# LoRA products of a feed-forward kernel by quarters of 128 tokens, with head and remainder stacked in one stationary operand

## The edit

The LoRA products are made for quarters of a block: 4 sequences, 64 ranks, 128 tokens. The 128 rows or columns of the stationary operand that 8 sequences filled now hold two things for 4 sequences. For A*x they hold gate and up (the products stay three, hi*hi, hi*lo, lo*hi). For A_down they hold head and remainder, so that two products, against the head and against the remainder of the activations, give t in two halves of the PSUM rows. For B the rows of adapters are gathered twice, the stationary operand has head and remainder stacked along the contraction, and t has its own stacked to match. The remainder times the remainder, which was left out before, is now part of some of these sums. Tiles move (expert bias, identity and B_down now share storage with others), so B_down of the second block is gathered and split later (step 9 in place of step 2), and the head and remainder of the expert bias are made in the second block.

```diff
+QT = P
+QB = BT // QT
+QS = QT // SEQ
+HALF = QS * RANK
+BD_SPLIT = (2, 9)
+A_QUARTERS = (2, 3, 0, 1)
...
-                act_copy(b_s[s][0][:, :, :], b_raw[s][:, :, :]).then_inc(gu_hi, 1)
+                for k in range(2):
+                    last = act_copy(b_s[s][rows_of(k), :, k, :], b_raw[s][rows_of(k), :, :])
+                last.then_inc(gu_hi, 1)
...
-                sub(b_s[s][1][:, :, :], b_raw[s][:, :, :], b_s[s][0][:, :, :]).then_inc(gu_lo, 1)
+                for k in range(2):
+                    last = sub(b_s[s][rows_of(1 - k), :, k, :], b_raw[s][rows_of(k), :, :], b_s[s][rows_of(k), :, k, :])
+                last.then_inc(gu_lo, 1)
...
+            def a_x_quarter(blk, q, first):
+                out = aux_ps[:, quarter(q)]
                 for c in range(HC):
-                    last = three(out[:, g * GT:(g + 1) * GT],
-                                 both(agu_s, ALLP, m * HC + c, slice(g * P, (g + 1) * P)),
-                                 both(x_s[blk], ALLP, c, slice(g * GT, (g + 1) * GT)),
-                                 start=(c == 0), stop=(c == HC - 1))
+                    at = slice(c * P, (c + 1) * P)
+                    last = three(out, [agu_s[k][:, q, at] for k in range(2)], [x_s[blk][:, k, c, quarter(q)] for k in range(2)],
+                                 start=(first and c == 0), stop=(c == HC - 1))
                 return last
...
             def b_a_x(m, s, out):
-                for g in range(GB):
-                    cols = slice(g * GT, (g + 1) * GT)
-                    last = three(out[:, cols], both(b_s[s], ALLP, g, slice(m * P, (m + 1) * P)), both(t_s[m], ALLP, cols),
-                                 stop=(g == GB - 1))
+                for q in range(QB):
+                    for k in range(2):
+                        last = pe.matmul(out[:, quarter(q)], b_s[s][:, q // 2, q % 2, m * P:(m + 1) * P], t_s[m][:, k, quarter(q)],
+                                         start=False, stop=(q == QB - 1 and k == 1), skip_group_check=True)
                 return last
...
             def down_step(st):
-                for g in range(GB):
-                    cols = slice(g * GT, (g + 1) * GT)
-                    three(td_ps[:, cols], both(ad_s[s], ALLP, slice(g * P, (g + 1) * P)), both(act_s[s], ALLP, cols),
-                          start=first and g == 0).then_inc(td_done, 1)
+                for q in range(QB):
+                    for k in range(2):
+                        last = pe.matmul(td_ps[:, quarter(q)], ad_s[s][:, q, :], act_s[s][:, k, quarter(q)],
+                                         start=(first and q == 0 and k == 0), stop=False, skip_group_check=True)
+                last.then_inc(td_done, 1)
...
-            def b_down(part, groups):
+            def b_down(part, quarters):
-                    for g in groups:
-                        cols = slice(g * GT, (g + 1) * GT)
-                        last = three(down_ps[h][:, cols], both(bd_s, ALLP, g, slice(h * P, (h + 1) * P)), both(t_s[2], ALLP, cols),
-                                     stop=True)
+                    at = slice(h * P, (h + 1) * P)
+                    for q in quarters:
+                        last = three(down_ps[h][:, quarter(q)], [bd_s[k][:, q, at] for k in range(2)],
+                                     [t_s[2][:, k, quarter(q)] for k in range(2)], stop=True)
```

More of the change, by code:

```diff
@@ L43 @@
 BB = BT // SEQ
+QT = P
+QB = BT // QT
+QS = QT // SEQ
+HALF = QS * RANK
 GROUPS = BLOCKS * GB
+ROW_COLS = GROUPS + TOKENS // P
 TC = BT // P
@@ L150, in build @@
         b_raw = [sb(f"b_raw{s}", [P, GB, GU]) for s in range(2)]
-        bd_raw = sb("bd_raw", [P, GB, H])
         a_raw = sb("a_raw", [P, BATCH, A_ROW])
-        x_s = [[sb(f"x_{k}{b}", [P, HC, BT], F32R) for k in ("hi", "lo")] for b in range(BLOCKS)]
+        x_s = [sb(f"x_s{b}", [P, 2, HC, BT], F32R) for b in range(BLOCKS)]
         w_s = [[sb(f"w_{k}{s}", [P, HC * GU + H], F32R) for k in ("hi", "lo")] for s in range(2)]
[L156 to L163, removed]
+        b_s = [sb(f"b_s{s}", [P, GB, 2, GU], F32R) for s in range(2)]
+        ad_s = [sb(f"ad_s{s}", [P, QB, 2 * HALF], F32R) for s in range(2)]
+        bd_s = [sb(f"bd_{k}", [P, QB, H], F32R) for k in ("hi", "lo")]
+        agu_s = [sb(f"agu_{k}", [P, QB, HC * P], F32R) for k in ("hi", "lo")]
+        t_s = [sb(f"t{m}", [P, 2, BT], F32R) for m in range(3)]
+        act_s = [sb(f"act_s{s}", [P, 2, BT], F32R) for s in range(2)]
         silu = sb("silu", [P, BT])
         act_f = sb("act_f", [P, BT])
+        t_f = (silu, act_f)
         down = sb("down", [P, HC, BT])
+        bd_raw = down
         logits = sb("logits", [P, TC, E])
@@ L174, in build @@
         wsum = sb("wsum", [P, BT])
[L176 to L180, removed]
+        ebias = wsum
+        mask = sb("mask", [P, QT + P])
+        block_diag = mask[:, 0:QT]
+        ident = mask[:, QT:QT + P]
+        ident_r = agu_s[0][:, 1, 0:P]
         ones = sb("ones", [2 * E, P], F32R)
@@ L183, in build @@
         rbias = sb("rbias", [1, E])
-        ebias_hi = sb("ebias_hi", [2 * E, H], F32R)
-        ebias_lo = sb("ebias_lo", [E, H], F32R)
+        ebias_hi = agu_s[0][:, 0, :]
+        ebias_lo = agu_s[1][0:E, 0, :]
         lane_sb = sb("lane_sb", [P, 1], I32)
-        rows_sb = sb("rows_sb", [P, GROUPS], I32)
+        rows_sb = sb("rows_sb", [P, ROW_COLS], I32)
         adapter_sb = sb("adapter_sb", [1, BATCH], I32)
-        idx_base = sb("idx_base", [P, GROUPS], I32)
+        idx_base = sb("idx_base", [P, ROW_COLS], I32)
         two_chunks = sb("two_chunks", [P, GB], I32)
@@ L366, in _, with gather_b_down @@
             pool.wait_ge(idx_ready, 2)
+            def gather_b_down(blk):
+                for q in range(QB):
+                    col = GROUPS + blk * QB + q
+                    pool.indirect_dma_start(bd_raw[:, q, :], None, b_down_tab[:, :],
+                                            bass.IndirectOffsetOnAxis(ap=idx_base[:, col:col + 1], axis=0)).then_inc(bd_loaded, 16)
             def body(st):
                 gather_b(st)
-                if st.known == 1:
-                    if st.blk:
-                        pool.wait_ge(bd_lo, st.blk)
-                    for g in range(GB):
-                        col = st.blk * GB + g
-                        pool.indirect_dma_start(bd_raw[:, g, :], None, b_down_tab[:, :],
-                                                bass.IndirectOffsetOnAxis(ap=idx_base[:, col:col + 1], axis=0)).then_inc(bd_loaded, 16)
+                if st.blk == 0 and st.known == 1:
+                    gather_b_down(0)
                 if st.blk and st.known == 4:
@@ L386, in body @@
                         nc.gpsimd.tensor_tensor(x_raw[:, h, :], x_raw[:, h, :], down[:, h, :], ALU.add).then_inc(added_p, 1)
+                    pool.wait_ge(added_p, HC)
+                    gather_b_down(1)
             for blk in range(BLOCKS):
@@ L400, in a_down_of, with a_gu_of, agu_at, ad_at @@
         def a_down_of(blk, j):
[L402 to L410, removed]
+            at = a_raw[:, blk * BB:(blk + 1) * BB, bass.ds(A_GU + j * RANK, RANK)]
+            return at.rearrange("p (q b) r -> p q b r", b=QS)
+        def a_gu_of(blk, q):
+            at = a_raw[:, blk * BB + q * QS:blk * BB + (q + 1) * QS, 0:A_GU]
+            return at.rearrange("p b (n r) -> p n b r", r=RANK)
+        def agu_at(k, q):
+            return agu_s[k][:, q, :].rearrange("p (n b r) -> p n b r", b=QS, r=RANK)
+        def ad_at(s, k):
+            return ad_s[s][:, :, k * HALF:(k + 1) * HALF].rearrange("p q (b r) -> p q b r", r=RANK)
+        def rows_of(k):
+            return slice(k * HALF, (k + 1) * HALF)
+        def quarter(q):
+            return slice(q * QT, (q + 1) * QT)
         def by_chunk(bank):
@@ L434, in split_agu @@
                     act.wait_ge(a_loaded, 16 * BB)
-                    act.wait_ge(t_done, 2 * blk)
+                    act.wait_ge(t_done, blk)
                 for g in A_ORDER:
@@ L440, in split_agu @@
                         act.wait_ge(a_early_rest, 16 * (ROWS - A_SYNC))
-                    act_copy(agu_at(0, g), a_gu_of(blk, g)).then_inc(agu_hi, 1)
+                    for q in (2 * g, 2 * g + 1):
+                        act_copy(agu_at(0, q), a_gu_of(blk, q)).then_inc(agu_hi, 1)
             def split_gu(st):
@@ L458, in split_d @@
                 act_copy(w_s[s][0][:, HC * GU:], w_raw[s][:, HC * GU:])
-                act_copy(ad_s[s][0][:, :].rearrange("p (b r) -> p b r", r=RANK), a_down_of(st.blk, st.j)).then_inc(d_hi, 1)
+                act_copy(ad_at(s, 0), a_down_of(st.blk, st.j)).then_inc(d_hi, 1)
             def t_head(blk, m):
                 act.wait_ge(t_masked, t_count(blk, m))
-                act_copy(t_s[m][0][:, :], t_f[:, :]).then_inc(t_hi, 1)
+                act_copy(t_s[m][:, 0, :], t_f[m % MATS][:, :]).then_inc(t_hi, 1)
             def router_exp(part):
@@ L487, in act_head @@
                 act.wait_ge(mul_done, st.n + 1)
```

(101 more changed lines are left out.)

18 lines of the change are left out of this document (7 added, 11 removed).

## What the kernel has to compute

```python
# x: 32 sequences x 32 tokens x H=512; F=1376; itok: one of 16 adapters for each sequence
def lora_add(base, inp, A, B):
    Ab, Bb = A[0][itok], B[0][itok]                  # (32, 16, in), (32, out, 16)
    t = einsum('bri,bni->bnr', Ab, inp)
    return base + einsum('bor,bnr->bno', Bb, t) * 0.5
gate = lora_add(x @ W_gate.T, x, A_gate, B_gate)
up   = lora_add(x @ W_up.T,   x, A_up,   B_up)
act  = silu(gate) * up
down = lora_add(act @ W_down.T, act, A_down, B_down)
scores = softmax(down @ router_weight.T + router_bias)      # 64 experts
w = the 8 largest scores of each token, the rest 0
out = x + down * w.sum(-1) + w @ expert_bias
```

## Where the time went without the edit

| | |
|---|---|
| time, median of 3 runs | 286.23 us (286.0 to 287.29) |
| span of the profiled execution (its own time was not listed) | 284.2 us |
| tensor engine: matmul busy | 273.6 us (96%), 1458 matmuls |
| tensor engine: weight loads busy (overlap the matmuls) | 232.5 us (82%), 1458 loads |
| vector engine busy | 137.5 us (48%) |
| scalar engine busy | 107.2 us (38%) |
| GpSimd busy | 75.2 us (26%) |
| mean granted clock of the tensor engine | 0.988 of full speed |
| chain that ended last | tensor engine 93%, DMA 3% |

### Profiler output for the unedited kernel

One profiled execution on the slowest core, in us unless ns is written; L12 is line 12 of the kernel. 1 busy time (PEld: TensorE's weight loads), 2 busy tenths in 40 slices (PEclk: granted clock), 3 DMA queues, 4 the chain that ended last, 5 costly groups with the idle time before them and its releaser, 6 DMA issues.

```text
span 284.2 us, 4112 instructions
## 1 busy us (share of the span) xinstructions
PE 273.6 (96%) x1458; PEld 232.5 (82%) x1458; DVE 137.5 (48%) x227; ACT 107.2 (38%) x178; POOL 75.2 (26%) x96
## 2 busy tenths in 40 slices
PE   6879999999999999999999989999999999999985
PEld 4559988888888888889988867788888888888863
DVE  1437678544344434543637497442443443413364
ACT  3444468324414414431536325143243244121610
POOL 2567232221121132320020498602202200000011
PEclk9999999999999999999999999999999999999995
DMA  5998726563173175530040430522421434000004
GB/s 169 328 371 226 247 93 210 178 205 143 37 217 129 37 235 198 181 138 2 0 150 0 148 111 2 166 87 82 145 106 44 148 89 169 0 0 1 2 0 148
DMA packets 14224, 35.10 MB, mean 123 GB/s; under 512 B 2276, under 2 KB 7012, under 8 KB 14212
## 3 DMA queue, kind: packets, MB, share of 16 engines
q1 hardware_dynamic: 11348, 26.72, 27.9%
q0 software_dynamic: 2864, 8.22, 9.3%
HBM read 32.84 MB, written 2.10 MB: 123 GB/s over the span
## 4 chain that ended last, share of the span: by engine, by line
PE 93%; DMA 3%; SPq 2%; DVE 1%; ACT 1%; issue 0%; DVEq 0%
PE down_ps L760 10%; PE down_ps L761 9%; PE down_ps L762 9%; PE up_ps L760 8%; PE up_ps L761 8%; PE gate_ps L760 8%; PE gate_ps L762 8%; PE up_ps L762 8%; PE gate_ps L761 8%; DMA w_raw<-w_in 3%; PE td_ps L760 3%; PE td_ps L762 3%; PE td_ps L761 3%; PE aux_ps L896 1%; PE down_ps L919 1%; PE down_ps L918 1%
## 5 line engine op out<-in xcount | busy, mean ns | idle before, releaser
L568 DVE TENSOR_TENSOR w_lo<-w_raw,w_hi 128x512 fp32r<-128x512 f32 (+2 forms) x47 | 44.1, 938 | 51.0 <-ACT ad_hi L398 36.2
L398 ACT ACTIVATE w_hi<-w_raw 128x512 fp32r<-128x512 f32 (+2 forms) x47 | 37.4, 797 | 42.8 <-PE down_ps L762 33.6
L347 POOL DMA_INDIRECT b_raw<-b_tab,idx x44 | 43.6, 990 | 24.6 <-POOL idx L343 14.6
L398 ACT ACTIVATE act_hi<-act_f 128x512 fp32r<-128x512 f32 x22 | 13.9, 631 | 69.9 <-DVE act_f L665 69.9
L665 DVE TENSOR_TENSOR act_f<-up_ps,silu 128x512 f32<-128x512 f32 x20 | 13.8, 690 | 47.1 <-issue 40.3
L760 PE MATMUL down_ps<-act_hi,w_hi 128*128 128x512 f32 x88 | 34.5, 392 | 0.0
L761 PE MATMUL down_ps<-act_lo,w_hi 128*128 128x512 f32 x88 | 34.5, 392 | 0.0
L762 PE MATMUL down_ps<-act_hi,w_lo 128*128 128x512 f32 x88 | 34.2, 389 | 0.0
L760 PE MATMUL gate_ps<-x_hi,w_hi 128*128 128x512 f32 x80 | 31.5, 394 | 1.8 <-DVE w_lo L568 1.8
L760 PE MATMUL up_ps<-x_hi,w_hi 128*128 128x512 f32 x80 | 31.6, 395 | 0.0
L343 POOL TENSOR_TENSOR idx<-idx,two_chunks 128x2 int32<-128x2 int32 x18 | 4.2, 233 | 102.6 <-DVE b_lo L568 102.6
(11 more groups left out here) (150 smaller groups left out, 550.9 us busy)
## 6 DMA issues: line engine op xcount, KB each, us to landing
w_raw<-w_in SPq DMA_DIRECT2D x19, 768.0 KB, 4.3
a_raw<-a_tab SPq DMA_DIRECT2D x23, 152.0 KB, 2.7
x_raw<-x_t SPq DMA_DIRECT2D x2, 1024.0 KB, 7.6
a_raw<-a_tab POOLq DMA_DIRECT2D x9, 152.0 KB, 5.3
x_raw<-x_t SPq DMA_DIRECT2D x4, 256.0 KB, 3.7
w_raw<-w_in SPq DMA_DIRECT2D x2, 512.0 KB, 7.6
out_t<-x_raw SPq DMA_DIRECT2D x2, 512.0 KB, 7.0
out_t<-down SPq DMA_DIRECT2D x4, 256.0 KB, 2.2
```

The costliest lines, as they stand in the source:

```text
L347: pool.indirect_dma_start(b_raw[st.slot][:, g, :], None, b_tab[:, :], bass.IndirectOffsetOnAxis(ap=at[:, g:g + 1], axis=0)).then_inc(b_loa ...
L398: return nc.scalar.activation(dst, src, ACT.Copy)
L568: return nc.vector.tensor_tensor(dst, src, raw(head), ALU.subtract)
```

## Measured

Slower: a run takes 7.6% more time than it did.

The changed kernel takes 308.99 us (median of 4 runs, 305.46 to 310.34) against 286.12 us before: 22.9 us more. The ratio of the times is 1.076 (95% interval 1.0686 to 1.0833) without the run of 310.34 us, which counts as a slow one. The runs differ by the tensor engine's clock: the mean granted clock was 0.975 of full speed in the run of 310.34 us, which is the one profiled, and 0.990 in that of 305.46 us. Runs of the kernel before had 0.982 to 0.991.

The account below looks back on a forecast made before the run. The tensor engine was taken as the bound, busy for all of 82.0 us from 48 to 130 us. At 0.116 us, 720 LoRA products take 83.5 us against 64.8 us, 18.7 us more: 304 us predicted, between 296 and 311 us.

Parts of the forecast that it names:

- main step: LoRA products on the tensor engine: stationary loading hides behind 256 columns but not 128, so each costs about 0.116 us.
- the sum behind it: 720 LoRA products of 128 columns at 0.107 to 0.12 us each, against 64.8 us before: 12 to 22 us more.
- a term that it had put at nothing: Extra half-tile copies of the scalar and vector engines, taken to be off the path; no time was added for them.
- The size of that term: 720 LoRA products at 0.116 us, read from the router's products, take 83.5 us: 18.7 us more than before.
- The step that failed: The claim that the scalar and vector engines' extra half-tile copies are off the path; no time was added for them.
- The way to the other side: Float32r stationary loads take half the router's time; LoRA products cost 0.065 us, kernel about 268 us; faster by over 0.5%: chance 0.19.

## Afterwards

### Why the prediction was right

It said 304 us, between 296 and 311 us, and 309.0 us was measured. Its main step held: a small product is as dear as the loading of its stationary operand. That the number fell inside the range is in part luck: the sum behind it allowed 12 to 22 us more, 22.9 us were measured, and some of these come from a term that it had put at nothing (below).

**The main cause.** The change makes 720 LoRA products of 128 columns out of 540 of 256, and one of 128 columns costs 0.1125 us where one of 256 cost 0.12 us. That is 720 x 0.1125 - 540 x 0.12 = 16.2 us of the 22.9 us, with the LoRA products of the steady step as the measure. What costs is the loading of the 128-column stationary operand, which no longer hides behind the columns moved: with only 64 of the 128 columns moved in the B products the step stayed at 10.93 us (10.95 us in the changed kernel), while with only 64 stationary columns in the A_down products eight of them fell from 0.89 to 0.49 us and the step to 10.53 us (this halves the rows they write as well, which no run separates). While 16 products of 128 columns ran, the loads were busy for all of the 1.73 us. With the down projection's LoRA products put back to 256 columns the step fell to 10.75 us and the kernel to 303.0 us; at one mean clock, 0.975, a run took 299.15 us and one of the changed kernel 309.78 us. In a stretch in which the granted clock is 0.50, eight products of 128 columns take 1.71 us, twice as long: the loading goes with the clock.

**The size of that term.** The prediction took 0.116 us from the router's products, whose 64 columns stand against 128 stationary ones, and so 18.7 us. The count by itself gave 16.2 us; with the waits dealt with, the whole difference was 18.0 us (304.3 against 286.35 us). The reading across from plain float32 to float32r was right to 3%. The 1.8 us between 16.2 and 18.0 us was not traced to its end: a part is that a steady step grew by 0.59 us where the count gives 24 x 0.1125 - 18 x 0.12 = 0.54 us, 1.1 us over 22 steps. Another part may be the filling itself: the nine idle products take 2.05 us, and the wait was only about 0.9 us in four traces without them.

**The step that failed.** "The extra half-tile copies of the scalar and vector engines are off the path." They are not off it in two places. In the second block the tensor engine waited 2.29 us (before: 0.80 us) for an addition that stands behind the split of B on the vector engine. There the two half-tile subtractions took 3.35 us where one of a whole tile had taken 1.77 us: a subtraction of 64 partitions takes as long as one of 128 (731 and 733 ns on average). With one of the two left out the wait was 0.6 us. In the first block, where the kernel before did not wait, the tensor engine waited for t, 2.1 us in the changed kernel's trace and about 0.9 us in four other traces with the same work up to there; ahead of t the vector engine makes four half-tile mask products in 2.78 us where it made two whole ones in 1.38 us.

The granted clock fell to 0.50 behind both waits of that trace. For the second wait other traces bear this out: it fell in all five in which the wait lasted 2.27 to 2.30 us, and not in the two in which it lasted 0.6 us. For the first they do not: behind 0.9 us it fell in two traces and stayed up in two. With one subtraction left out and the first wait filled by idle products, the clock stayed up and the median was 304.3 us. So the waits and the clock together are 309.0 - 304.3 = 4.7 us of the 22.9 us, by medians of runs whose ranges overlap (3.9 us without the run of 310.34 us). The changed kernel's one run at a mean clock of 0.990 took 305.46 us, and the three runs with both edits at 0.990 to 0.992 took 304.04 to 304.36 us: at like clocks 1.1 to 1.4 us are left. An estimate from this one run is that the lower clock makes up the larger part of the 4.7 us.

**The way to the other side.** That float32r operands load in half the time, so that 128 columns cost 0.065 us and the kernel 268 us, did not come about: 0.1125 us was measured. (No row gives 0.065 us; half of a 256-column product's 0.12 us would be 0.06 us.)

The Trainium skill, on the page "TensorE: Matmul & The Clock Gate", section "LDWEIGHTS (loading the stationary operand)", puts a load, in ns, at the number of stationary columns divided by 1.2, which gives an estimate of 107 ns for 128 columns and 53 ns for 64. The traces come near it: 0.105 to 0.1125 us a product with 128 stationary columns, 0.061 us with 64.

On the same page of the Trainium skill, the section "Back-to-back issue gap" gives about 81 ns for a sustained product of 128 columns; by that figure 720 products would take an estimated 58 us, less than the 64.8 us of the 540 before. This kernel's float32r products took 112 ns, and the measurement decides.

### What to carry to other kernels

Count stationary loads, not only columns: against a 128-column stationary operand, products of 64 and of 128 columns cost the same here, 0.10 to 0.11 us, and one of 256 hardly more, 0.12 us. So fewer columns saved next to nothing, and every added product cost a whole load. To price a small product, look in the profile for one with still fewer columns against the same stationary width, and take its spacing. Splitting an elementwise tile into halves along the partitions doubled its cost here, and an engine that is idle half of the time can still be the last to arrive in the few places where its queue is long. Before a difference of a few us is put down to an edit, compare runs at like mean clocks: here the changed kernel took 309.78 us at 0.975 and 305.46 us at 0.990.

### What the runs showed of the hardware

- With 128 float32r stationary columns, eight products take 0.81 us with 64 columns moved and 0.84 us with 128; with 64 stationary columns and 128 moved, 0.49 us. At a granted clock of 0.50 the eight of 128 by 128 take 1.71 us.
- A subtraction of 64 partitions by 512 took 731 ns on average (44 of them), one of 128 partitions by 512 took 733 ns (22, in the kernel before). In the stretch where GpSimd ran elementwise work of 128 by 512 beside them, a subtraction took 1.68 us (64 partitions) and 1.77 us (128).
- The length of a wait of the tensor engine does not by itself tell whether the clock falls. Behind 2.1 us it was 0.50 for some 6 us, and at 1.00 in the trace with idle products in that wait. Behind the wait for the split weights that ends near 16 us in every kernel it stayed at 1.00 after 2.96 us in the kernel before, and fell to 0.50 after 1.91 us with the down projection's LoRA products put back.
